# Copying the experts' weights to DRAM in 256 pieces of 32 rows instead of 64 of 128

**Trace summary.** The page is one execution under the profiler, slowest core; times in us unless marked ns, Lnnn a source line. Parts: engine busy times, 40 slices in busy tenths (PEclk is TensorE's granted clock), DMA queues, the critical chain, the costliest instruction groups (busy, mean ns, idle before and its releaser), DMA issues. The chain is left out here.

```text
span 2637.7 us, 46487 instructions; the slowest of 8 cores (2613.6 to 2637.7 us)
## 1 busy us (share of the span) xinstructions
PE 2072.8 (79%) x17505; PEld 988.8 (37%) x17625; DVE 827.4 (31%) x1840; ACT 1321.9 (50%) x1498; POOL 452.1 (17%) x445
## 2 busy tenths in 40 slices
PE   2445888698899987988989876732888888888996
PEld 1222242142332422423324222321555555555563
DVE  4343453444434435344444113451011111111111
ACT  2325777587788786977979981110111111111111
POOL 2000000000100000001000000123334444444441
PEclk9667899899999998998999997755899999999998
DMA  7222233323342332432233326179999999999994
GB/s 202 72 72 52 49 62 70 52 53 73 61 79 51 69 71 47 77 64 58 58 64 67 65 51 185 21 77 180 308 289 296 299 292 296 292 298 298 299 301 108
DMA packets 74793, 361.29 MB, mean 137 GB/s; under 512 B 15416, under 2 KB 28328, under 8 KB 48560
## 3 DMA queue, kind: packets, MB, share of 16 engines
q0 software_dynamic: 44048, 305.64, 45.3%
q1 hardware_dynamic: 30528, 52.68, 8.4%
HBM read 384.74 MB, written 104.28 MB: 185 GB/s over the span
## 5 line engine op out<-in xcount | busy, mean ns | idle before, releaser
L509 ACT ACTIVATE arena<-PB,arena 128x1024 bf16<-128x1024 f32 x1024 | 1070.6, 1113 | 284.4 <-PE PB L422 260.5
L1092 ACT ACTIVATE arena<-PB,arena 128x256 bf16<-128x256 f32 x368 | 149.5, 474 | 680.5 <-PE PB L1034 390.3
L422 PE MATMUL PB<-arena 64*128 64x512 bf16 x2048 | 411.2, 397 | 67.5 <-ACT arena L509 35.2
L433 PE MATMUL PB<-arena 128*64 128x512 bf16 x2048 | 428.5, 415 | 16.2 <-DVE arena L642 14.1
L1034 PE MATMUL PB<-arena 128*128 128x256 bf16 x2944 | 349.1, 277 | 41.9 <-issue 33.9
L1014 PE MATMUL PB<-arena 128*128 128x512 bf16 x1426 | 327.0, 386 | 2.9 <-issue 0.7
L1034 PEld LDWEIGHTS PB<-arena 128*128 128x128 bf16 x2944 | 289.0, 99 | 103.0 <-issue 61.9
L345 PE MATMUL PB<-arena 128*64 128x512 bf16 x1536 | 278.4, 416 | 39.3 <-DVE arena L575 36.2
L422 PEld LDWEIGHTS PB<-arena 64*128 64x128 bf16 x2048 | 104.3, 93 | 324.1 <-issue 297.0
L433 PEld LDWEIGHTS PB<-arena 128*64 128x64 bf16 x2048 | 113.6, 107 | 259.4 <-issue 259.4
L1014 PEld LDWEIGHTS PB<-arena 128*128 128x128 bf16 x1472 | 144.5, 99 | 169.6 <-issue 11.6
(11 more groups left out here) (134 smaller groups left out, 1453.6 us busy)
## 6 DMA issues: line engine op xcount, KB each, us to landing
w1b<-w1t POOLq DMA_DIRECT2D x32, 1024.0 KB, 8.7
w2b<-w2t POOLq DMA_DIRECT2D x32, 1024.0 KB, 8.0
arena<-x_roll SPq DMA_DIRECT2D x48, 512.0 KB, 6.0
arena<-arena SPq DMA_DIRECT2D x384, 32.0 KB, 1.9
out<-arena SPq DMA_DIRECT2D x16, 512.0 KB
arena<-wp POOLq DMA_DIRECT2D x8, 768.0 KB, 8.2
x2d<-arena SPq DMA_DIRECT2D x16, 256.0 KB, 4.1
arena<-wo POOLq DMA_DIRECT2D x1, 2048.0 KB, 18.6
```

The source lines that it names most:

```text
L422: r = e.matmul(pb[(n % 2) * 2 + hp], a_k[p % 2][hp * 64:(hp + 1) * 64, j * 128:(j + 1) * 128], a_q[p % 2][hp * 64:(hp + 1) * 64, c * 512:( ...
L433: r = e.matmul(pb[4][hp * 64:hp * 64 + 64, :], a_v[p % 2][:, j * 128 + hp * 64:j * 128 + hp * 64 + 64], a_p[:, (n % NP) * 1024 + hp * 512: ...
L509: e.activation(out=a_p[:, (n % NP) * 1024:(n % NP + 1) * 1024], in_=PB[:, (n % 2) * 1024:(n % 2 + 1) * 1024], func=AF.Exp, bias=s_bias[:, ...
L1092: r = e.activation(out=e_h[t % 2][:, hf * TS:(hf + 1) * TS], in_=pb[(8 * t + n) % 3][:, hh * TS:(hh + 1) * TS], func=AF.Relu, bias=e_b1[t ...
```

**Old kernel.**

| what | value |
|---|---|
| measured time, median of 3 (lowest to highest) | 2634.19 us (2632.55 to 2638.39) |
| profiled execution, span of the slowest core (core 2) | 2637.7 us |
| spans of the 8 cores | 2613.6 to 2637.7 us |
| busy: TensorE / ScalarE / VectorE / GpSimd | 2072.8 / 1321.9 / 827.4 / 452.1 us |
| 730 to 930 us, inside the attention: TensorE busy, ScalarE busy, DMA share | 182.69 us, 164.28 us, 0.34 |
| last copy issued; last division of the attention begins | 1557.6 us; 1578.69 us |

**Computes.**

```python
xn = layernorm(layernorm(x)) * gamma
q, k, v = heads(xn @ Wq), heads(xn @ Wk), heads(xn @ Wv)     # 16 heads of 64
q = rotary(q) * 64 ** -0.5;  k = rotary(k) @ W_bilinear
x = x + softmax(q @ k.T) @ v @ Wo
xt = layernorm(x)
w, idx = top_k(xt @ Wg.T + bg, 2);  w = softmax(w)            # 8 experts
h = relu(xt @ W1[e].T + b1[e]);  y = h @ W2[e].T + b2[e]      # hidden 2048
x = x + sum of w * y over the two experts of a row
```

**Modification.** Each copy of 128 rows is issued as four of 32 rows. A piece of `w1` and a piece of `w2` alternate, one every four steps, where a copy of `w1` and one of `w2` alternated every sixteen. All bytes, their order within a table, and the wait for all copies at the end are kept.

```diff
                         if k == 2 and p + 2 < NPAIR:
                             w_scale(p + 2)
-                        r0 = (4 * p + k) * 128
-                        e.dma_start(out=w1b[r0:r0 + 128, :], in_=w1t[r0:r0 + 128, :]
-                                    ).then_inc(idle_st, 16)
-                        e.wait_ge(exp_ok, 128 * p + 32 * k + 17)
-                        e.dma_start(out=w2b[r0:r0 + 128, :], in_=w2t[r0:r0 + 128, :]
-                                    ).then_inc(idle_st, 16)
-                e.wait_ge(idle_st, 16 * (2 + NEXP * 8))
+                        for q in range(8):
+                            e.wait_ge(exp_ok, 128 * p + 32 * k + 4 * q + 1)
+                            r0 = (4 * p + k) * 128 + q // 2 * 32
+                            src, dst = ((w1t, w1b), (w2t, w2b))[q % 2]
+                            e.dma_start(out=dst[r0:r0 + 32, :], in_=src[r0:r0 + 32, :]
+                                        ).then_inc(idle_st, 16)
+                e.wait_ge(idle_st, 16 * (2 + NEXP * 32))
```

**Effect.** New time over old: 0.9893, so faster.

The changed kernel takes 2610.48 us (median of 4, 2607.52 to 2659.33) against 2636.29 us for the kernel before in the same comparison: a ratio of 0.9893, with a 95% interval of 0.9851 to 0.9935, so 26 us less. The longest run of the changed kernel was in a slower state of the chip, and the ratio leaves it out.

What follows compares the result with a forecast made beforehand. TensorE was taken to set the pace in the attention, with holes from VectorE's late rotary steps. Half of 92.5 us of waits, 46 us, was taken off and nothing else, giving 2588 us, range 2548 to 2628 us.

Steps and rivals of the forecast that it cites:

- Late rotary steps cost TensorE time, and smaller copies give it back: Attention, pairs 1 to 7: half of TensorE's 92.5 us in three waits behind the rotary step would go, 46 us.
- It is the length of a copy that holds the partners: Rotary step: partner transfers, 1.9 us as a rule, are held for about a copy's 8.0 us; a piece takes 2 us.
- Nothing else on the path: Beyond the 46 us nothing on the path changes; GpSimd's 256 issues at 0.49 us each fit between its waits.
- The last piece lands before the last division ends: End of the attention: the last piece, issued some 12 steps later, still lands before VectorE's final division ends.
- The strongest way to the other side: Pieces hit all blocks' partners; where slack is gone, each of 84 loses half a microsecond more: 2670 us; slower had chance 0.11.
- The sum: Whole kernel: 46 us of the 92.5 us gone and nothing else on the path, giving 2588 us.

**Why the prediction was right in the total and wrong in the place.**

The main cause of the 26 us on the slowest core is that neighbouring cores no longer enter the second block, which gathers the experts' weights, together: they enter it 27 to 66 us apart, where it was 5 to 11. On core 2 the second block gave 25.8 us of 31.5, the attention 5.7. With the early, odd cores alone held back past their neighbours' arrival, the kernel took 1.0010 of the time before instead of 0.9893. Nothing was added to the even cores, and they ended on average only 4.7 us before those of the kernel before, not 27.9 as in the profiled runs of the change. In the profiled run with the hold the three pairs that entered 3 to 7 us apart needed 1081.9 to 1110.4 us for the second block, and the one pair 33 us apart 1073.0 and 1057.2 us. When the odd cores of the kernel before were held back by some 48 us, they ended only 19 us later and their neighbours 9 us earlier.

Which part the neighbours share is not shown, only where some of the time lies. The wait for the store of the residual rows took 26.1 to 40.9 us on the eight cores before and 11.0 to 23.9 us in the changed kernel; on core 2, with 27.4 and 23.1 us, it is a small part of the 25.8. On that core the experts' work began 248.2 us into the block before and 239.6 us after, so some 17 us were gained in the experts' work itself, where over 600 us the DMA engines, at a share of 0.99 and 1.00, moved 294 and then 298 GB/s. In the run with the odd cores held, the store's wait on core 2 was 45.57 us, and its DMA engines moved 87 GB/s in it, those of its neighbour 98. The Trainium skill states on the page "HBM Reference", section "Specifications (TRN2)", that the two cores of a domain share its bandwidth. The direction agrees; 87 GB/s is far below the share of about 358 GB/s per core that it gives, so bandwidth alone does not explain it.

Step by step:

- **Late rotary steps cost TensorE time, and smaller copies give it back.** This held: TensorE's waits on core 2 at the norm, the projections and the scores for a late square or query cast, which were to lose half, fell from 92.5 to 33.0 us. It holds on every core when only this is done: with four pieces issued back to back at the moments of the old copies, the attention ended 41 us earlier on the mean of the cores, even and odd alike.
- **It is the length of a copy that holds the partners, the four transfers of 32 KB that a rotary product waits for, and a piece is a quarter of it.** Mis-sized, and only part of the reason. A piece was put at 2 us and lands in 4.0, half a copy's 8.0. The longest landing of a partner fell by about as much when the pieces were spread, from 8.6 to 11.4 us to 4.8 to 6.1 on the eight cores. But with four pieces back to back it stayed at 7.9 to 11.4 us, and VectorE's total wait for partners fell on every core all the same, to 208.2 to 230.0 us from 253.6 to 276.5; spread, it fell to 225.5 to 237.7 on the odd cores and did not fall on the even ones, 273.8 to 285.9. One copy with its packets halved from 32 to 16 KB but still one transfer brought that wait to 230.6 to 260.8 us and gained the attention only 7 us. So what lets partners through is for the most part that the copy is several transfers. The Trainium skill says on the page "DMA: Bandwidth & Descriptors", section "Queues, rings and completion order", that a DMA engine takes turns between queues and drains a whole packet of several descriptors before it switches. If a transfer's share on an engine is such a packet, and what the profile counts are its descriptors, cutting the transfer helps and cutting its descriptors does not. The mean start of the second block agrees (1520 against 1555 us, 1562 before), but the turns themselves are in no trace here.
- **Nothing else on the path.** This step failed. TensorE's wait for VectorE's copy of the values' accumulator at the end of a chunk of 32 steps grew from 14.1 to 49.5 us on core 2, and its wait for the query cast at the projection of the values from 9.2 to 21.5. On the even cores the rotary product now starts beside GpSimd's weight scaling in 4 or 5 of six pairs; at 488 us on core 2 it did so after 7.86 us of waiting for its partners, took 5.16 us instead of 0.43, and TensorE stood 6.9 us behind it. With the scaling moved from step 64 of a pair to step 96 the wait for the accumulator's copy fell to 17.9 us, the even cores' attention ended some 24 us earlier on the same chip, and the kernel took 0.9844 of the time before. What keeps the odd cores ahead even then is open: the even cores' VectorE still waits 271.8 to 277.0 us for its partners and that of the odd ones 244.3 to 257.7, though their median landings differ by little (2.6 to 2.7 and 2.4 to 2.6 us).
- **The last piece lands before the last division ends.** This held: it was issued at 1561.92 us and landed 3.8 us later; the division began at 1570.07 us. The second block still began 3.2 us after the division's end, where it was 0.3 us before and, with four pieces back to back, 0.3 us again; what held it is not shown.
- **The strongest way to the other side, half a microsecond lost on each of 84 blocks.** That makes 42 us and 2676, not the 2670 that was written. It did not come. On core 2 VectorE waited for partners at 77 of its rotary products instead of 70, but the attention of the even cores ended between 5.7 us earlier and 10.8 us later than before.
- **The sum.** 46 us were expected, all in the attention, and 26 us measured, on the slowest core mostly in a block that the prediction left out. That it lies in the range is luck. Two misses of opposite sign met: most of the attention's gain was lost on the even cores, and the second block gave its own.

**What to carry to other kernels.**

When small transfers that a tight loop waits for share the DMA engines with bulk copies, cut the bulk into several transfers first and test it before spreading them in time: here four pieces back to back freed the attention of 41 us on the mean of the cores, even and odd alike, while the spread pieces left half the cores where they were. The kernel as a whole gained no more by it (0.9898 of the time before, and 0.9893 spread), as the neighbours then entered the next block 3 to 15 us apart. Read the time of a program on many cores by stage and by core: a change in one stage moves the moments at which neighbours meet in the next, and on the slowest core that gave 25.8 of the 31.5 us. And look at what an engine that stands in order runs into once its delays move, as the weight scaling did.

**What the runs showed of the hardware that was not expected.**

- A product on VectorE that takes 0.43 us takes 5.16 us if it starts just after a product of 5.31 us on GpSimd. The Trainium skill, page "SBUF — State Buffer", section "Who interferes with whom", describes this: a VectorE instruction with two inputs in SBUF contends with a GpSimd instruction that reads SBUF, and the later one waits. The trace agrees: the product ended 0.3 us after GpSimd's.
- The same copies as small transfers spread in time kept the DMA engines busier: from 1440 to 1500 us on core 2 the software queue took 36.3% of the engines' time for 4.19 MB before and 41.4% for 3.93 MB after, which is 22% more per byte. As many transfers issued four at a time took 33.8% for 3.67 MB, 6% more per byte, so most of it goes with the spreading and not with the number.
- Cores that were held some 48 us before a block in which the DMA engines are busy throughout (a share of 0.99 to 1.00 over 600 us) ended only 19 us later on average, and their unheld neighbours 9 us earlier.
